# One-core vision tower: unused products in the last octet, one normalising instruction per tile, and two small set-ups moved

## The chip, the cores and the metric

The kernel runs on one core of a Trainium2 chip. The metric is the device time of one execution in microseconds. The engines are called PE (TensorE), DVE (VectorE), ACT (ScalarE), POOL (GpSimd) and SP (SyncE).

## What is computed

64 images are cut into 36 patches each and embedded into 192 channels; a selective state scan runs over all 2304 tokens; a layer norm follows, then a gated mixture of experts with a second layer norm. The change touches what lies between the scan and the experts.

```python
h = tok_ref(x, W, b, pos_emb)                  # patches @ W + b + pos
h = _layernorm(h + attn_ref(h, ...), axis=-1)  # attn_ref: the scan, 192 channels x 16 states
...
def _layernorm(x, axis=-1, eps=1e-05):
    m = jnp.mean(x, axis=axis, keepdims=True)
    v = jnp.var(x, axis=axis, keepdims=True)
    return (x - m) / jnp.sqrt(v + eps)
...
scores = softmax(einsum('td,ed->te', x, gate_w))          # 8 experts
w, idx = top 2 of the best 2 of 4 groups of (scores + gate_b)
out = sum over the 2 experts of w * expert_ffn(x) + shared_ffn(x)
h = _layernorm(h + out, axis=-1)
```

## The kernel before

Every engine has one program, written by hand; semaphores are the only link between them, and each engine works in the order in which its program stands.

**The octets.** The scan goes over 8 octets of 8 images (W = 296 columns each, one of 37 being a separator). `octet` on PE (L560) has 8 steps. In step m PE spreads u for a step ahead (`spread_u`, L472), and adds the states of step m-1 (`add_states`, L513), DVE multiplies, scans (L1100) and multiplies by C (L1112, tile `ch`), and POOL sums. The last octet has no next octet to prepare, so PE has little in it. There, in steps 5, 6 and 7 (`m >= STEPS - EARLY`), `to_tokens(0)`, `(1)` and `(2)` stand.

**From channels to tokens and back.** The 2304 tokens make 18 tiles of 128, taken in 9 pairs (PAIRS = 9, MT = 2). For pair b:

- PE, `to_tokens(b)` (L527, L528): turns the pair's channels into tokens, 128 channels from `res_low` and 64 from `res_high` per tile, into bank b % 3 of PSUM. EARLY = 3 banks, so pair b waits for the normalising of pair b-3 (`s_norm`).
- DVE, `statistics(b)` (L1195 to L1203): mean and variance of both tiles.
- POOL, `root(b)` (L987, L990): 1/sqrt and -mean/sqrt.
- ACT, `norm(b)` (recorded on L728, the line of the helper `fn`): writes `hn`, 192 channels and the last 64 of them a second time, two instructions a tile.
- PE, `to_channels(b)` (L539): four transposes of `hn`.
- ACT, `leading(b)`: the parts h_hi and tail_hi; DVE, `second_parts(b)` (L1208, L1210): h_lo and h_tail.
- PE, `logits_product(b)` (L549): five products with the gate weights `gate_r` (8 columns); ACT, `logits_out(b)`; PE, `logits_turned(b)` (L556).

PE's rounds after the last octet go to_channels(b), to_tokens(b+3), logits_product(b-1), logits_turned(b-2). These rounds are called the turning stage below. After the nine rounds the expert products follow (L664), beside which DVE picks the experts.

**Small set-ups.** DVE rounds the gate weights into `gate_r` (L1223, L1226) and sets the constant rows `comb_rows` to 1 (L1219) after the statistics of the first three pairs and ahead of `second_parts(0)`. `s_ones` counts the constant rows for SP and POOL. `warm` (L598) is an older helper: nine products of ones at the very start of the program.

Of the kernel before, what the change touches and what calls it, by code (L numbers as in the profile page):

```python
# [5 lines left out]
F32 = mybir.dt.float32  # L6
BF16 = mybir.dt.bfloat16
F32R = mybir.dt.float32r
ALU = mybir.AluOpType
ACT = mybir.ActivationFunctionType  # L10
# [3 lines left out]
IMAGES, PATCHES, D, STATES = 64, 36, 192, 16  # L14
D0, D1 = 128, 64
# [4 lines left out]
OCTS = IMAGES // OCT  # L20
# [7 lines left out]
MT = 2  # L28
PAIRS, MW = TILES // MT, MT * 128
EARLY = 3  # L30
# [46 lines left out]
def vit_tower(nc, patches, w_tok, vecs, pos, w_bc, w_dt, w_dtp, ident, pair_ident, bc_pick,  # L77
              gate_w, gate_b, below, w13_low, w13_tail, w13_rest, w2, out):
    with ExitStack() as ctx:
# [6 lines left out]
        psum = ctx.enter_context(nc.psum_tensor("psum", [128, 8, 512], F32))  # L86
# [12 lines left out]
        w_delta = sb("w_delta", [128, 2, 256])  # L99
        id_sb = sb("id_sb", [128, 128])  # L100
# [10 lines left out]
        ones_sb = sb("ones_sb", [128, 128])  # L111
# [4 lines left out]
        gate_w_sb = sb("gate_w_sb", [128, 2, EXPERTS])  # L116
# [8 lines left out]
        gate_r = sb("gate_r", [128, 4, EXPERTS], F32R)  # L125
# [7 lines left out]
        st6 = sb("st6", [128, PAIRS, MT, 6])  # L133
# [8 lines left out]
        res_high = sb("res_high", [128, OCTS * TOK])  # L142
# [3 lines left out]
        def of_expert(t, e):  # L146
            if e < CH:
                return t[:, e, :, 0:HID]
            c = (e - CH) * GRP
            return t[:, c:c + GRP, :, HID:128].rearrange("p s r i -> p r s i")  # L150

        def raw_expert(t, e):
            if e < CH:
                return t[:, e % GRP, :].rearrange("p (r i) -> p r i", i=HID)
            return t[:, e % GRP, :].rearrange("p (r s i) -> p r s i", s=GRP, i=SUBW)
# [40 lines left out]
        hn = sb("hn", [128, EARLY, MT, D + D1])  # L196
# [20 lines left out]
        comb_rows = sb("comb_rows", [NE, TOKENS])  # L217
# [18 lines left out]
        s_w1, s_w2, s_patch = sem("weights1_in"), sem("weights2_in"), [sem("patch_in0"), sem("patch_in1")]  # L236
# [5 lines left out]
        s_bc, s_bcact = sem("b_product"), sem("b_copied")  # L242
# [8 lines left out]
        s_gate, s_lg, s_lgs = sem("gate_weights_split"), sem("logits_product"), sem("logits_copied")  # L251
        s_ones, s_bias_in = sem("constant_rows_set"), sem("expert_biases_in")
# [23 lines left out]
        N_CONSTS, N_W1, N_W2 = 3, 4, 3  # L276
# [17 lines left out]
        def _(sp):  # L294
# [96 lines left out]
                sp.wait_ge(s_ot, t + 1)  # L391
                sp.dma_start(out_v[:, t:t + 1, :], ot[:, t % 2:t % 2 + 1, :]).then_inc(s_out[t % 2], 16)

            sp.wait_ge(s_ones, 1)
            sp.wait_ge(s_rowc, 1)
            rows_to_dram(0, FIRST)
            for b in range(2):
# [22 lines left out]
        def _(pe):  # L420
# [97 lines left out]
            def to_tokens(b):  # L518

                if b < EARLY:  # L520
                    pe.wait_ge(s_v, OCTS * STEPS)
                else:
                    pe.wait_ge(s_norm, b - EARLY + 1)
                pe.wait_ge(s_res, CREDIT + 2 * (((b + 1) * MW - 1) // TOK + 1))
                for k in range(MT):
                    cols, off = slice((b * MT + k) * 128, (b * MT + k + 1) * 128), k * D
                    nc.tensor.transpose(psum[:, b % EARLY, off:off + D0], res_low[:, cols], id_sb[:, :])  # L527
                    mm = nc.tensor.transpose(psum[:, b % EARLY, off + D0:off + D], res_high[0:D1, cols],  # L528
                                             id_sb[0:D1, 0:D1])
                mm.then_inc(s_rtr, 1)  # L530

            def to_channels(b):
# [27 lines left out]
            def octet(o, par, uses, next_states, next_tokens):  # L560

                for m in range(STEPS):
                    if m == 0:
                        c_product(o, par)
                    if m and (m + AHEAD < STEPS or next_states):
                        pe.wait_ge(s_v, o * STEPS + m + AHEAD)
                        if m + AHEAD in (STEPS, STEPS + 1):
                            pe.wait_ge(s_u, o * 2 + m + AHEAD - STEPS + 3)
                        spread_u((par + (m + AHEAD) // STEPS) % 2, (m + AHEAD) % STEPS)
                    if m == 1:  # L570
                        surplus(o, next_states)
                    if next_states and m in PROJECT_A:
                        project(o + 1, 1 - par, PROJECT_A[m])
                    if next_tokens and m in EMBED_A:
                        embed(o + 2, par, uses + 1, *EMBED_A[m])
                    if m:
                        add_states(o, par, m - 1)
                    if not next_states and m >= STEPS - EARLY:
                        to_tokens(m - (STEPS - EARLY))
                    if next_states and m in PROJECT_B:  # L580
                        project(o + 1, 1 - par, PROJECT_B[m])
                    if next_tokens and m in EMBED_B:
                        embed(o + 2, par, uses + 1, *EMBED_B[m])
                    if next_tokens and m == STEPS - 1:
                        project(o + 2, par, 0)
                if next_states:
                    pe.wait_ge(s_v, (o + 1) * STEPS + AHEAD)
                    spread_u(1 - par, AHEAD)
                add_states(o, par, STEPS - 1)


            PROJECT_A, PROJECT_B = {1: 2, 2: 3}, {}
            EMBED_A, EMBED_B = {4: (3, 5), 5: (7, 9), 6: (10, 12)}, {3: (0, 3), 4: (5, 7), 5: (9, 10)}
# [36 lines left out]
            with pe.Fori(0, LOOPED // 2) as o2:  # L630
                for par in range(2):
                    octet(o2 * 2 + par, par, o2, True, True)
            octet(OCTS - 2, 0, OCTS // 2 - 1, True, False)
            octet(OCTS - 1, 1, OCTS // 2 - 1, False, False)

            for b in range(PAIRS):
                to_channels(b)
# [88 lines left out]
        def _(act):  # L726
            def fn(out, in_, f, s=None, **kw):
                i = nc.scalar.activation(out, in_, f, **kw)  # L728
                return i.then_inc(s, 1) if s is not None else i
# [119 lines left out]
            def norm(b):  # L849
                act.wait_ge(s_nmr, b + 1)  # L850
                for k in range(MT):
                    own = dict(scale=rstd[:, b, k:k + 1], bias=nmr[:, b, k:k + 1])
                    fn(hn[:, b % EARLY, k, 0:D0], psum[:, b % EARLY, k * D:k * D + D0], ACT.Identity, None, **own)
                    i = fn(hn[:, b % EARLY, k, D0:].rearrange("p (c n) -> p c n", c=2),
                           psum[:, b % EARLY, k * D + D0:(k + 1) * D].unsqueeze(1).to_broadcast([128, 2, D1]),
                           ACT.Identity, None, **own)
                i.then_inc(s_norm, 1)

            def leading(b):
# [33 lines left out]
            def rows_copied(first, last):  # L893
# [5 lines left out]
                           psum[0:EXPERTS, 2 * slot + (at - first) // 4, 0:(end - at) * 128], ACT.Copy)  # L899
                i.then_inc(s_rowc, 1)  # L900

            act.wait_ge(s_bias_in, 16 * (CH + 2 * GRP))
            for b in range(BLOCKS):
                for c in range(CH):
# [10 lines left out]
        def _(pool):  # L915
# [87 lines left out]
            def out_rstd(t):  # L1003
                pool.wait_ge(s_ostat, t * 3 + 3)
                nc.gpsimd.tensor_tensor(orstd[:, t % 2:t % 2 + 1], oeps[:, t % 2:t % 2 + 1], minus_half[:, 0:1],
                                        ALU.pow).then_inc(s_orstd, 1)

            pool.wait_ge(s_gl, PAIRS)
            for par in range(2):
                nc.gpsimd.memset(share[par][HID:128, GRP:2 * GRP], 1.0).then_inc(s_ones, 1)  # L1010
# [10 lines left out]
        def _(dve):  # L1021
# [146 lines left out]
            for part in (1, 6):  # L1168
                states(0, 0, part)
                if part == 1:  # L1170
                    dve.wait_ge(s_raw, 32)
                    for e in range(GRP):
                        V.tensor_copy(of_expert(w_hi, e), raw_expert(first_low, e))
                        V.tensor_copy(of_expert(wt_hi, e), raw_expert(first_tail, e)).then_inc(s_whi, 1)
            for k in range(2):
                dve.wait_ge(s_emb, 3 + k)
                V.tensor_copy(xt[:, 1, k, :], psum[:, 7 - k, 0:W]).then_inc(s_xt, 1)
# [14 lines left out]
            def statistics(b):  # L1192
                dve.wait_ge(s_rtr, CREDIT + b + 1)
                for k in range(MT):
                    V.bn_stats(st6[:, b, k, :], psum[:, b % EARLY, k * D:(k + 1) * D]).then_inc(s_ln, 1)  # L1195
                dve.wait_ge(s_idle, CREDIT + b)
                dve.wait_ge(s_ln, b * (2 * MT + 1) + MT)
                V.memset(idle[0:1, 0:1], 0.0).then_inc(s_idle, 1)
                for k in range(MT):
                    V.bn_aggr(mv[:, b, k, :], st6[:, b, k, :]).then_inc(s_ln, 1)  # L1200
                dve.wait_ge(s_ln, b * (2 * MT + 1) + 2 * MT)
                V.tensor_scalar(minus_mean[:, b, :], mv[:, b, :, 0], -1.0, None, ALU.mult)
                V.tensor_scalar(mv_eps[:, b, :], mv[:, b, :, 1], 1e-5, None, ALU.add).then_inc(s_ln, 1)  # L1203
# [12 lines left out]

            V.tensor_copy(id_r[:, :], id_sb[:, :])
            V.tensor_copy(pair_r[:, :], pair_sb[:, :])
            V.memset(comb_rows[:, :], 1.0).then_inc(s_ones, 1)  # L1219

            dve.wait_ge(s_w2, 16 * N_W2)
            for k in range(2):
                V.tensor_copy(gate_r[:, 2 * k, :], gate_w_sb[:, k, :]).then_inc(s_gate, 1)  # L1223
            dve.wait_ge(s_gate, 2)
            for k in range(2):
                V.tensor_tensor(gate_r[:, 2 * k + 1, :], gate_w_sb[:, k, :], gate_r[:, 2 * k, :].bitcast(F32),  # L1226
                                ALU.subtract).then_inc(s_gate, 1)

            for b in range(PAIRS):
                second_parts(b)  # L1230
# [243 lines left out]
```

## Time and profile before

| what | value |
|---|---|
| times of 3 runs | 575.06, 577.39, 578.67 us (median 577.39) |
| the profiled execution | 577.92 us, its span 576.1 us |
| granted PE clock, mean | 0.903 |
| PE busy | 484.1 us (84%) |
| DVE busy | 469.5 us (81%) |
| ACT busy | 295.8 us (51%) |
| POOL busy | 219.8 us (38%) |

The span runs from the first to the last instruction; some 1.8 us of the execution's time lie around it. The granted clock is given as a share of 2.4 GHz, 0.50 being 1.2 GHz. All times of rows are microseconds from the span's start.

### The profile page before, as it was taken

What the parts mean: (1) busy time and instruction counts of PE and PEld (TensorE: products, weight loads), DVE (VectorE), ACT (ScalarE), POOL (GpSimd) and SP (SyncE); (2) the same over time, 40 slices, a digit from 0 to 9 for tenths busy, and PEclk for the clock granted to TensorE, in tenths of its full rate; (3) what the DMA queues carried; (4) which work ended last, traced back from release to release, by engine and by line L of the source; (5) the groups of instructions that cost most, each with busy time, mean ns of one, the idle gap of its engine ahead of it and who ended that gap; (6) DMA issues with size and microseconds to landing.
All of it is one profiled execution on the core that took longest, in us unless ns stands there. A gap on an engine that the chain in (4) does not pass through costs nothing.

```text
span 576.1 us, 7800 instructions
## 1 busy us (share of the span) xinstructions
PE 484.1 (84%) x2569; PEld 337.3 (59%) x2569; DVE 469.5 (81%) x763; ACT 295.8 (51%) x576; POOL 219.8 (38%) x187
## 2 busy tenths in 40 slices
PE   8678879778798787976485679978999999999994
PEld 6444334334343333433121256877999999999993
DVE  1648999999999999999999974699867677867773
ACT  1556677476774767748772076433243233333230
POOL 0414434544345443454495931104322222323222
PEclk9896999979999899999757555999999999999999
DMA  8136191661916619066193010007021120403000
GB/s 289 65 94 174 43 263 29 159 172 37 268 26 152 180 33 235 0 164 188 49 220 84 0 48 0 2 3 166 7 71 32 34 70 8 99 7 97 9 7 27
DMA packets 26943, 52.05 MB, mean 90 GB/s; under 512 B 7057, under 2 KB 16784, under 8 KB 26914
## 3 DMA queue, kind: packets, MB, share of 16 engines
q1 hardware_dynamic: 25986, 51.36, 34.9%
q10 hardware_dynamic: 928, 0.33, 0.2%
q8 instruction: 15, 0.25, 0.2%
q14 instruction: 14, 0.11, 0.1%
HBM read 47.93 MB, written 3.67 MB: 90 GB/s over the span
## 4 chain that ended last, share of the span: by engine, by line
PE 39%; DMA 15%; DVE 15%; ACT 13%; issue 9%; SPq 7%; POOL 1%; DVEq 0%; ACTq 0%; POOLq 0%
PE psum L664 21%; DMA abar<-lnd_rows 11%; PE psum L701 7%; SPq L320 4%; DVE h L1100 3%; DVE ch L1112 3%; DMA lnd_rows<-lnd 3%; SPq L327 3%; DVE v L1080 2%; ACT zr L728 2%; ACT abar L728 2%; ACT ze L728 2%; ACT L785 2%; PE psum L539 2%; PE psum L549 1%
## 5 line engine op out<-in xcount | busy, mean ns | idle before, releaser
L921 POOL TENSOR_TENSOR vsum<-v 128x888 f32<-128x888 f32 x63 | 108.1, 1715 | 152.5 <-DVE h L1100 142.2
L1100 DVE TENSOR_TENSOR_SCAN h<-abar,vsum 128x888 f32<-128x888 f32 x64 | 137.0, 2141 | 6.2
L728 ACT ACTIVATE abar<-abar,decay_bias 128x288 f32<-128x288 f32 x186 | 86.0, 526 | 61.6 <-DMA abar<-lnd_rows 61.4
L728 ACT ACTIVATE h<-psum,bias_sb 128x384 f32<-128x384 f32 (+1 forms) x84 | 48.8, 581 | 113.5 <-PE psum L664 113.5
L472 PE MATMUL psum<-u,spread 32*128 32x288 f32 x384 | 53.2, 491 | 42.5 <-DVE v L1080 21.8
L1298 DVE SCALAR_TENSOR_TENSOR prod<-psum,bias_sb,h 128x384 f32<-128x384 f32 (+1 forms) x84 | 51.5, 613 | 38.8 <-ACT h L728 38.5
L1080 DVE TENSOR_TENSOR v<-psum,b_rows 128x864 f32<-128x864 f32 x64 | 66.3, 1036 | 4.0 <-PE psum L472 3.9
L1112 DVE TENSOR_TENSOR ch<-h,psum 128x864 f32<-128x864 f32 x64 | 66.8, 1044 | 1.5 <-PE psum L489 0.8
L472 PEld LDWEIGHTS psum<-u,spread 32*128 32x128 f32 x384 | 21.2, 198 | 75.4 <-DVE v L1080 42.9
L664 PE MATMUL psum<-h_hi,w_hi 128*128 128x384 f32 (+1 forms) x168 | 59.2, 353 | 1.1 <-DVE prod L1298 1.1
L435 PE MATMUL psum<-patch_sb,w_tok_sb 128*128 128x296 f32 x192 | 60.1, 438 | 0.0
L664 PE MATMUL psum<-h_tail,wt_lo 128*128 128x384 f32 (+1 forms) x168 | 56.5, 336 | 0.0
L664 PE MATMUL psum<-h_hi,w_lo 128*128 128x384 f32 (+1 forms) x168 | 56.4, 336 | 0.0
L664 PE MATMUL psum<-h_tail,wt_hi 128*128 128x384 f32 (+1 forms) x168 | 56.4, 336 | 0.0
L664 PE MATMUL psum<-h_lo,w_hi 128*128 128x384 f32 (+1 forms) x168 | 56.4, 336 | 0.0
L513 PE MATMUL psum<-ch,gather 128*32 128x288 f32 x384 | 48.6, 458 | 8.5 <-DVE ch L1112 8.5
L701 PE MATMUL psum<-w_sb,g 128*128 128x192 f32 (+1 forms) x252 | 47.1, 340 | 2.7 <-POOL g L1001 2.7
L435 PEld LDWEIGHTS psum<-patch_sb,w_tok_sb 128*128 128x128 f32 x192 | 34.2, 193 | 22.9 <-issue 16.2
L1001 POOL TENSOR_TENSOR g<-g,res_low 128x384 f32<-128x384 f32 x18 | 18.9, 1063 | 66.9 <-DVE g L1321 35.7
L701 PEld LDWEIGHTS psum<-w_sb,g 128*128 128x128 f32 (+1 forms) x252 | 42.0, 196 | 2.8 <-POOL g L1001 2.8
L1001 POOL TENSOR_TENSOR g<-g,res_high 128x384 f32<-128x384 f32 x18 | 18.2, 1010 | 53.0 <-DVE g L1321 53.0
L664 PEld LDWEIGHTS psum<-h_hi,w_hi 128*128 128x128 f32 (+1 forms) x168 | 31.1, 185 | 2.6 <-DVE prod L1298 2.2
(199 smaller groups left out, 828.0 us busy)
## 6 DMA issues: line engine op xcount, KB each, us to landing
abar<-lnd_rows SPq DMA_DIRECT2D x62, 444.0 KB, 8.7
patch_sb<-in_patches_dram SPq DMA_DIRECT2D x7, 888.0 KB, 11.5
res_low<-comb_rows_out SPq DMA_DIRECT2D x3, 864.0 KB, 6.2
res_high<-comb_rows_out SPq DMA_DIRECT2D x3, 864.0 KB, 6.2
lnd_rows<-lnd SPq DMA_DIRECT2D x48, 37.0 KB
out_dram<-ot SPq DMA_DIRECT2D x18, 96.0 KB, 1.6
raw_low<-in_w_low_dram SPq DMA_DIRECT2D x2, 576.0 KB, 7.1
raw_tail<-in_w_tail_dram SPq DMA_DIRECT2D x2, 576.0 KB, 8.4
```

What stands on the lines that cost most here:

```text
L435: nc.tensor.matmul(bank(7 - half, 128, W), w_tok_sb[:, c, half * 128:half * 128 + 128], patch_sb[:, par, c, :], start=(c == 0), stop=False)
L472: mm = nc.tensor.matmul(images(bank(i, 128, W))[:, :, 1:], spread[rows, q, :], images(u[rows, par, k * W:(k + 1) * W])[:, :, 1:], start=Tr ...
L513: mm = nc.tensor.matmul(images(psum[r * 32:r * 32 + 32, b, 0:W])[:, :, 1:], gather[:, q, :], images(ch[:, m % 2, i, :])[:, :, 1:], start=F ...
L664: mm = nc.tensor.matmul(psum[0:n, bank_of, 0:BW], w[:, c, role, 0:n], x[:, cols], start=(i == 0), stop=(i == 4))
L701: mm = nc.tensor.matmul(psum[:, out_bank(t), 0:D], g[0:n, b % 2, c, j * 128:(j + 1) * 128], w2_sb[0:n, c, :], start=False, stop=(c == CH - ...
L728: i = nc.scalar.activation(out, in_, f, **kw)
L921: nc.gpsimd.tensor_tensor(vsum[:, m % 2], v[:, m % 2, 0:3 * W], v[:, m % 2, 1:3 * W + 1], ALU.add).then_inc(s_vs, 1)
L1001: nc.gpsimd.tensor_tensor(g[0:n, par, c, :], g[0:n, par, c, :], part, ALU.mult).then_inc(s_g, 1)
L1080: V.tensor_tensor(tokens_of(v[:, m % 2, 0:3 * W]), psum[:, 0:3, 0:W].rearrange("p i (n s) -> p i n s", s=SLOT)[:, :, :, 1:], images(b_rows ...
L1100: V.tensor_tensor_scan(f3(h[:, :, :]), f3(abar[:, m % AB]), vsum[:, m % 2], 0.0, ALU.mult, ALU.add).then_inc(s_h, 1)
L1112: V.tensor_tensor(tokens_of(f3(ch[:, m % 2])), tokens_of(f3(h[:, :, :])), images(psum[:, 3, 0:W])[:, :, 1:].unsqueeze(1) .to_broadcast([12 ...
L1298: V.scalar_tensor_tensor(out=prod[0:n, own, :], in0=psum[0:n, 2 * SLOTS[b, c, own][0], 0:BW], scalar=bias_sb[0:n, c, own:own + 1], in1=h3[ ...
```

## The change

Four edits.

1. PE: `warm_end(n)` issues n products of `ones_sb` with `w_delta` (256 columns, f32) into bank 7, whose results nobody reads: three after each `to_tokens` of the last octet, and seven behind the last octet. A wait on `s_bcact` ahead of the last octet guards bank 7.
2. PE and ACT: a tile's place in the bank grows from 192 to 256 columns. `to_tokens` turns the 64 high channels twice, so that `norm` is one instruction of 256 columns a tile in place of two of 128.
3. `comb_rows` is set by POOL behind its last `root`, no longer by DVE; `s_ones` counts 3 for SP, and ACT waits for 1 ahead of the experts.
4. DVE rounds the gate weights in the prologue, behind the first octet's `states(0, 0, 6)`.

```diff
-            sp.wait_ge(s_ones, 1)
+            sp.wait_ge(s_ones, 3)
...
                 for k in range(MT):
-                    cols, off = slice((b * MT + k) * 128, (b * MT + k + 1) * 128), k * D
+                    cols, off = slice((b * MT + k) * 128, (b * MT + k + 1) * 128), k * MW
                     nc.tensor.transpose(psum[:, b % EARLY, off:off + D0], res_low[:, cols], id_sb[:, :])
-                    mm = nc.tensor.transpose(psum[:, b % EARLY, off + D0:off + D], res_high[0:D1, cols],
-                                             id_sb[0:D1, 0:D1])
+                    for at in (off + D0, off + D):
+                        mm = nc.tensor.transpose(psum[:, b % EARLY, at:at + D1], res_high[0:D1, cols],
+                                                 id_sb[0:D1, 0:D1])
...
                         to_tokens(m - (STEPS - EARLY))
+                        warm_end(3)
...
+            def warm_end(n):
+                for _ in range(n):
+                    nc.tensor.matmul(bank(7, 128, 256), ones_sb[:, :], w_delta[:, 0, :], start=True, stop=True)
...
+            pe.wait_ge(s_bcact, OCTS)
             octet(OCTS - 1, 1, OCTS // 2 - 1, False, False)
+            warm_end(7)
...
-                    fn(hn[:, b % EARLY, k, 0:D0], psum[:, b % EARLY, k * D:k * D + D0], ACT.Identity, None, **own)
-                    i = fn(hn[:, b % EARLY, k, D0:].rearrange("p (c n) -> p c n", c=2),
-                           psum[:, b % EARLY, k * D + D0:(k + 1) * D].unsqueeze(1).to_broadcast([128, 2, D1]),
-                           ACT.Identity, None, **own)
+                    i = fn(hn[:, b % EARLY, k, :], psum[:, b % EARLY, k * MW:(k + 1) * MW], ACT.Identity, None, **own)
...
+            act.wait_ge(s_ones, 1)
             act.wait_ge(s_bias_in, 16 * (CH + 2 * GRP))
...
+            nc.gpsimd.memset(comb_rows[:, :], 1.0).then_inc(s_ones, 1)
             pool.wait_ge(s_gl, PAIRS)
...
+            dve.wait_ge(s_w2, 16 * N_W2)
+            for k in range(2):
+                V.tensor_copy(gate_r[:, 2 * k, :], gate_w_sb[:, k, :]).then_inc(s_gate, 1)
+            dve.wait_ge(s_gate, 2)
...
-            V.memset(comb_rows[:, :], 1.0).then_inc(s_ones, 1)
```

On PE, the end of the last octet and the start of the turning stage, before. L513 are the states of a step, L527 and L528 to_tokens, L539 to_channels.

```order
L513 MATMUL psum<-ch,gather 32x8x36 x3
L527 MATMUL psum<-id_sb,res_low 128x128
L528 MATMUL psum<-id_sb,res_high 128x64
L527 MATMUL psum<-id_sb,res_low 128x128
L528 MATMUL psum<-id_sb,res_high 128x64
L513 MATMUL psum<-ch,gather 32x8x36 x3
L539 MATMUL psum<-id_sb,hn 128x128 x4
```

The same place now (L529 is the line of L528 before, L540 that of L539, L596 is warm_end).

```order
L513 MATMUL psum<-ch,gather 32x8x36 x3
L527 MATMUL psum<-id_sb,res_low 128x128
L529 MATMUL psum<-id_sb,res_high 128x64 x2
L527 MATMUL psum<-id_sb,res_low 128x128
L529 MATMUL psum<-id_sb,res_high 128x64 x2
L596 MATMUL psum<-w_delta,ones_sb 128x256 x3
L513 MATMUL psum<-ch,gather 32x8x36 x3
L596 MATMUL psum<-w_delta,ones_sb 128x256 x7
L540 MATMUL psum<-id_sb,hn 128x128 x4
```

Three products stand ahead of the states of the next step, seven ahead of the first to_channels, and each to_tokens has two transposes more.

## Rows read from the trace of the kernel before

**Rows 1.** Busy time by stretch (columns: stretch, length, PE, PEld, DVE, ACT, POOL, PEclk, DMA, GB/s)

```profile
317.40:330.70 13.30, 8.34 (x36) 2.95 (x36) 12.70 (x10) 0.00 (x0) 13.30 (x8) 0.50 0.00 0
...
331.30:334.36 3.06, 0.00 (x0) 0.00 (x0) 2.60 (x20) 2.26 (x7) 2.07 (x5) 0.50 0.15 37
334.36:357.94 23.58, 23.58 (x97) 14.95 (x97) 14.04 (x61) 16.29 (x51) 5.96 (x14) 0.50 0.10 25
...
357.94:362.87 4.93, 3.96 (x29) 2.44 (x28) 1.62 (x4) 2.97 (x10) 0.00 (x0) 0.96 0.00 0
```

**Rows 2.** Timeline of PE, one round of the turning stage at 1.2 GHz (start, duration)

```profile
343.57 1.11 PE L539 MATMUL psum<-id_sb,hn 128*128 128x128 f32 x4
344.48 0.42 PE L527 MATMUL psum<-id_sb,res_low 128*128 128x128 f32 x1
344.83 0.37 PE L528 MATMUL psum<-id_sb,res_high 64*128 64x64 f32 x1
345.13 0.47 PE L527 MATMUL psum<-id_sb,res_low 128*128 128x128 f32 x1
...
345.82 0.59 PE L549 MATMUL psum<-h_hi,gate_r 128*8 128x256 f32 x2
...
346.99 0.38 PE L556 MATMUL psum<-id_sb,logits 8*128 8x8 f32 x2
347.30 1.11 PE L539 MATMUL psum<-id_sb,hn 128*128 128x128 f32 x4
```

**Rows 3.** Timeline of PE, the end of the turning stage at 2.4 GHz

```profile
360.14 0.40 PE L549 MATMUL psum<-h_hi,gate_r 128*8 128x256 f32 x2 [0.39 <-DVE h_tail L1210]
...
360.82 0.28 PE L556 MATMUL psum<-id_sb,logits 8*128 8x8 f32 x2
361.44 0.40 PE L549 MATMUL psum<-h_hi,gate_r 128*8 128x256 f32 x2 [0.34 <-DVE h_tail L1210]
```

**Rows 4.** Timeline of PE, the last steps of the last octet

```profile
326.50 1.18 PE L513 MATMUL psum<-ch,gather 128*32 128x288 f32 x6 [1.69 <-DVE ch L1112]
327.62 0.48 PE L527 MATMUL psum<-id_sb,res_low 128*128 128x128 f32 x1
...
330.12 1.18 PE L513 MATMUL psum<-ch,gather 128*32 128x288 f32 x6 [1.03 <-DVE ch L1112]
334.36 1.11 PE L539 MATMUL psum<-id_sb,hn 128*128 128x128 f32 x4 [3.07 <-ACT hn L728]
```

**Rows 5.** Busy time by stretch, around changes of the clock (columns as in rows 1)

```profile
358.40:361.70 3.30, 2.58 (x21) 1.59 (x20) 1.62 (x4) 2.14 (x7) 0.00 (x0) 1.00 0.00 0
...
382.30:385.60 3.30, 1.37 (x11) 1.28 (x12) 3.06 (x12) 1.10 (x3) 0.00 (x0) 1.00 0.00 0
...
399.30:402.70 3.40, 0.68 (x4) 0.68 (x5) 3.30 (x5) 0.84 (x2) 3.40 (x4) 1.00 0.17 38
...
310.60:313.90 3.30, 3.30 (x13) 0.99 (x10) 3.30 (x3) 2.59 (x6) 1.35 (x1) 0.50 0.24 2
```

**Rows 6.** Timeline of PE, six f32 products of 296 columns at 2.4 GHz

```profile
29.71 3.15 PE L435 MATMUL psum<-patch_sb,w_tok_sb 128*128 128x296 f32 x12
32.70 0.66 PE L441 MATMUL psum<-pos_sb,id_sb 128*128 128x296 f32 x2
```

**Rows 7.** Timeline of DVE: the set-ups, and two pairs in a row

```profile
334.66 1.98 DVE L1219 MEMSET comb_rows<- 9x2304 f32 x1 [0.41 <-issue]
...
337.65 0.62 DVE L1195 BATCH_NORM_STATS2 st<-psum 128x6 f32<-128x192 f32 x2
...
339.56 0.62 DVE L1195 BATCH_NORM_STATS2 st<-psum 128x6 f32<-128x192 f32 x2
```

**Rows 8.** Timeline of ACT: the normalising of a pair, and a copy of 256 columns

```profile
343.65 1.46 ACT L728 ACTIVATE hn<-psum,nmr,rstd 128x128 f32<-128x128 f32 x4
345.02 0.36 ACT L728 ACTIVATE h_hi<-psum 128x256 fp32r<-128x256 f32 x1
```

**Rows 9.** Timeline of POOL: the last root's second part, and the first of two settings of constant rows

```profile
355.98 0.20 POOL L990 TENSOR_TENSOR nmr<-minus_mean,rstd 128x2 f32<-128x2 f32 x1
363.00 1.05 POOL L1010 MEMSET res_low<- 32x1152 f32 x1 [6.82 <-PE psum L556]
```

**Rows 10.** Timeline of DVE in the prologue, where the gate weights are rounded now

```profile
26.59 1.57 DVE L1069 TENSOR_TENSOR dl<-dl,rs 128x592 f32<-128x592 f32 x1
29.91 0.47 DVE L1177 COPY xt<-psum 128x296 f32<-128x296 f32 x1 [1.76 <-PE psum L441]
```

More of the change, by code:

```diff
@@ L1174, in _ @@
                         V.tensor_copy(of_expert(wt_hi, e), raw_expert(first_tail, e)).then_inc(s_whi, 1)
+            dve.wait_ge(s_w2, 16 * N_W2)
+            for k in range(2):
+                V.tensor_copy(gate_r[:, 2 * k, :], gate_w_sb[:, k, :]).then_inc(s_gate, 1)
+            dve.wait_ge(s_gate, 2)
+            for k in range(2):
+                V.tensor_tensor(gate_r[:, 2 * k + 1, :], gate_w_sb[:, k, :], gate_r[:, 2 * k, :].bitcast(F32),
+                                ALU.subtract).then_inc(s_gate, 1)
             for k in range(2):
@@ L1194, in statistics @@
                 for k in range(MT):
-                    V.bn_stats(st6[:, b, k, :], psum[:, b % EARLY, k * D:(k + 1) * D]).then_inc(s_ln, 1)
+                    V.bn_stats(st6[:, b, k, :], psum[:, b % EARLY, k * MW:k * MW + D]).then_inc(s_ln, 1)
                 dve.wait_ge(s_idle, CREDIT + b)
@@ L1218, in _ @@
             V.tensor_copy(pair_r[:, :], pair_sb[:, :])
-            V.memset(comb_rows[:, :], 1.0).then_inc(s_ones, 1)
[L1221 to L1227, printed above, removed]
             for b in range(PAIRS):
```

## The prediction

> **What bounds the kernel now.** I read the stage table first, since the change touches only the last octet and the turning stage. In [rows 1] the reader is to see three things. In the last octet (317.4 to 330.7) DVE is busy 12.70 of 13.30 us and PE 8.34: DVE sets the pace there, PE waits. Then comes a gap of 3.06 us in which PE does nothing, while statistics, root and normalising of the first pairs run. Then, from 334.36 to 357.94, PE is busy in all of 23.58 us, DVE in 14.04, ACT in 16.29, POOL in 5.96: PE is the bound of the turning stage, and its clock stands at 0.50, which is 1.2 GHz, all that time. Only for the last 4.93 us is it 2.4 GHz (0.96 in the row), and PE then has small waits. The whole stage takes 28.51 us, and what follows (the first expert products and DVE's choice of experts) starts with its end, so a microsecond saved here is a microsecond of the kernel.
>
> Next I read PE's timeline. One round at 1.2 GHz takes 347.30 - 343.57 = 3.73 us, without idle time [rows 2]: to_channels 0.91, to_tokens 1.34 (344.48 to 345.82), logits 1.17, the turned logits 0.31. At 2.4 GHz the five logits products take 360.82 - 360.14 = 0.68 us [rows 3] in place of 1.17. So the price of the low clock is about half of 23.58 us, and the question of this change is whether the clock is high in the stage.
>
> **Part 1, the unused products.** Six f32 products of 296 columns take 32.70 - 29.71 = 2.99 us at 2.4 GHz [rows 6], 0.498 each. For 256 columns that is 0.43 us, and 0.86 at 1.2 GHz. Three of them are 1.3 or 2.6 us, seven 3.0 or 6.0.
>
> In the last octet the states of a step take 327.62 - 326.50 = 1.12 us at 1.2 GHz and to_tokens 1.34; before both PE waited 1.69 us for `ch` [rows 4]. A step is some 4 us long. With the two extra transposes (below, 0.6 at 1.2 GHz) and three products a step's work on PE is 1.12 + 1.34 + 0.6 + 2.6 = 5.7 us at 1.2 GHz, more than a step, and 2.9 us at 2.4 GHz, less than one. So the first step with products runs over by 1.5 us or more, with PE busy without a break, mostly in full-width products. In [rows 5] a stretch in which PE was busy all of its 3.30 us at 1.2 GHz (310.6 to 313.9) is followed by 2.4 GHz. I expect the clock to rise during step 6, after which PE catches up: DVE's next steps need the states of two steps before, so an overrun of one step reaches nobody. If it rises a step later, the last states come some 1.3 us late. I charge 0.8 us for this, between 0 and 1.5.
>
> Behind the octet, seven products at 2.4 GHz (3.0 us) fill the gap of 3.06 us that PE idles away [rows 1, 4]; at that clock they delay nothing. Queued behind them is the first to_channels, and all rounds behind it.
>
> **What the high clock gives.** The 23.58 us at 1.2 GHz become 11.8. The 4.93 us at the end stay. Two more transposes per pair, for the six pairs that are turned in this stage: a small transpose takes 345.13 - 344.83 = 0.30 us at 1.2 GHz [rows 2]; none stands in the trace at 2.4 GHz, so its cost lies between 0 (hidden beside its neighbours) and 0.30; I take half, 0.15, as all of the work on PE follows the clock, so 12 x 0.15 = 1.8 us. Sum: 11.8 + 1.8 + 4.9 = 18.5 us, 10.0 less than 28.51. Such rounds are no longer free of waits: in [rows 3] PE waits 0.34 and 0.39 us a round at this clock. For nine rounds I take 0.2 each, 1.8 us (between 0 and 3.5). Left: 8.2 us.
>
> Would another engine take over? A full round is then about 0.46 + 0.67 + 0.30 + 0.68 + 0.2 = 2.3 us on PE. DVE needs 339.56 - 337.65 = 1.91 us a pair when it runs without a pause [rows 7]. ACT needs 1.37 (343.65 to 345.02) for the normalising of a pair [rows 8], and two copies and the logits behind it, some 2.2 in all. So PE stays the bound, but closely.
>
> **Part 2, one normalising instruction per tile.** Four instructions of 128 columns take 1.37 us, 0.34 each, while a copy of 256 columns takes 0.36 [rows 8]. One of 256 with scale and bias costs between 0.27 and 0.69 (twice the old one); I take 0.45, the nearer to a copy, so 0.9 a pair in place of 1.37. ACT then has 1.7 us a round. At 1.2 GHz this is hidden behind PE and gives nothing; at 2.4 GHz it keeps ACT below PE. Ahead of the first to_channels it is on the path: 0.5 us earlier, though the seven products end only then, so I count 0.1. With the 0.8 of the octet the sum is -8.2 - 0.1 + 0.8 = -7.5 us.
>
> **Part 3, the constant rows.** DVE loses 1.98 us at 334.66 [rows 7], which delays the second parts of pair 0. PE was busy with other work meanwhile, so at 1.2 GHz it was hidden; at 2.4 GHz it would show as up to 1 us, and its going is part of why I allow only 0.2 us of waits a round. On POOL, 1152 columns take 1.05 us [rows 9], so 2304 take about 2.1. They stand behind the last root, ended at 356.2, and ahead of work that waited until 363.00: 6.8 us of cover. If the stage shrinks by 8 us both ends move together. Cost nothing. The new waits of SP and ACT on `s_ones` are met long before their turn; behind SP's stands the first rows_to_dram, which waits for the chosen experts anyway.
>
> **Part 4, the gate weights.** Four small DVE instructions, some 0.6 us, go where DVE idles 1.76 us (28.16 to 29.91) [rows 10]; nothing else is delayed. If that cover were gone, 0.6 us.
>
> **Against the profiled execution.** 577.92 - 7.5 = 570.4; it was 0.5 above the median of 577.39, so 570 beside the runs shown.
>
> **Rivals.** (a) *The clock falls inside the stage.* At full clock the logits products are 0.68 us of a 2.3 us round, the rest are transposes. For this rival: from 334.36 to 357.94 PE was busy without a break with transposes and a third of products, and the clock did not rise in 23.58 us [rows 1]. Against it: the stretch 358.4 to 361.7, the same kind of work, kept 2.4 GHz with PE busy 2.58 of 3.30 us, and 382.3 to 385.6 kept it with 1.37 of 3.30; it fell behind 399.3 to 402.7, where PE was busy 0.68 of 3.40 [rows 5]. If it falls after the first two rounds, four rounds take 3.73 + 0.6 = 4.3 us: 3.5 + 17.2 + the last three rounds as before (8.1) = 28.8, against 28.51, and the time is 577 to 578; falling later, it is between 571 and 577. The rule that speaks for it: the Trainium skill ("TensorE: Matmul & The Clock Gate", section "Part 4: PE-mode transpose") says that transposes do not count as activity for the clock; the trace agrees for the rise, as the 23.58 us show, and by it the time would be that of this rival, 577. (b) *The chain between the engines sets the round.* to_channels, h_hi and tail_hi on ACT, second parts on DVE, then logits: if rounds settle at 3.0 us by this latency, six rounds give back 4 us more: 574. For it: the waits on `h_tail` in [rows 3]; against: the logits of a pair come a round later. (c) *Slower: the clock does not rise in the last octet.* Then each step's 5.7 us against some 4 makes the last states 5 us late, the seven products take 6.0 us against a gap of 3.06 (3 us), and twelve transposes at 0.30 cost 3.6: +11.6, so 589. It decides when the first stretch of unbroken products fails to raise the clock; [rows 5] speak against it. A rise in the gap alone (the seven products at 1.2 GHz, then 2.4 GHz) would cost about 8 and give 8: no change.
>
> **How the numbers follow.** Forecast 0.50, at 567 to 573; (a) 0.30, at 571 to 578; (b) 0.12, at 573 to 575; (c) 0.08, from 579 to 589. One per cent, about what a measurement of this kernel can tell from no change, is 5.8 us: below 571.6 is faster, above 583.2 slower. Faster: 0.50 x 0.8, plus 0.07 of (a) = 0.47. Slower: most of (c), 0.06. Same: 0.47. The low end is 10.0 + 0.5 saved with no waits, 567; the high end takes in all of (a), 578.5; that leaves out (c) and little else.
>
> **What would show each step.** Right: granted clock 1.00 from about 325 on through the whole turning stage; rounds of 2.3 to 2.5 us; first to_channels within 0.5 us of 334.4; the stage 20 to 21 us long; normalising in two instructions of about 0.45 us; nothing moved before 300 us. Wrong: a clock of 0.50 in the middle of the stage (a); rounds at full clock with waits near 0.7 us on `h_tail` or `hn` (b); the last L513 of the octet after 332 us (c).

## The result, and the profile after

The changed kernel takes 572.87 us (median of 17 runs, 569.06 to 577.48), the kernel before 578.29 us in the same comparison (17 runs, 575.06 to 580.40). The ratio is 0.9906, 95% interval 0.9881 to 0.9931: 5.4 us faster, 0.94%. The forecast was 570 and 7.5 us. The profiled execution took 569.57 us, 8.35 less than that of before.

The ratios here and below leave out executions more than 1.5% above the fastest of the same kernel, while the medians take in all.

The stage table of the changed kernel, cut at its own events (columns as in [rows 1]). The rows are: the last octet until the clock rose, the rest of it, the seven products, the turning stage up to where the clock fell, the fall, and the whole stage.

```profile
317.64:324.47 6.83, 5.64 (x21) 3.04 (x24) 6.53 (x5) 0.00 (x0) 6.83 (x5) 0.50 0.00 0
324.47:331.30 6.83, 6.83 (x43) 3.85 (x42) 6.50 (x9) 0.00 (x0) 6.67 (x4) 1.00 0.00 1
331.30:334.47 3.17, 3.17 (x17) 2.72 (x15) 2.63 (x20) 2.24 (x6) 2.15 (x5) 1.00 0.13 32
334.47:351.78 17.31, 16.15 (x117) 11.03 (x116) 11.63 (x56) 13.90 (x39) 7.52 (x15) 1.00 0.15 34
351.78:355.19 3.41, 3.17 (x15) 1.81 (x16) 1.63 (x4) 1.24 (x4) 0.31 (x1) 0.50 0.02 5
334.47:356.19 21.72, 20.07 (x137) 13.24 (x135) 13.26 (x60) 15.51 (x43) 7.83 (x15) 0.92 0.12 28
```

The reader sees the clock at 0.50 up to 324.47, then 1.00, through the seven products and on for 17.31 us of the stage. It answers to [rows 1], where 23.58 us stood at 0.50. The stage is 21.72 us long, not 28.51: 6.8 us. The other 1.6 us of the 8.35 lie behind the stage: before, it takes 213.23 us from 362.87 to the end, after 211.61 from 356.19. The kernel before had a fall of the clock there, at 402.7, in this one execution; in its second trace the same part takes 211.61 us, so these 1.6 us are not counted for the change. Ahead of the place where the clock fell (351.78) PE had waited twice, as the next rows show.

PE's timeline of the changed kernel (start, duration): the seven products, one round, and the waits of the last rounds.

```profile
329.24 1.56 PE L596 MATMUL psum<-w_delta,ones_sb 128*128 128x256 f32 x6
330.73 0.69 PE L513 MATMUL psum<-ch,gather 128*32 128x288 f32 x6
331.35 3.29 PE L596 MATMUL psum<-w_delta,ones_sb 128*128 128x256 f32 x14
334.47 0.60 PE L540 MATMUL psum<-id_sb,hn 128*128 128x128 f32 x4
...
342.67 0.66 PE L540 MATMUL psum<-id_sb,hn 128*128 128x128 f32 x4
343.17 0.27 PE L527 MATMUL psum<-id_sb,res_low 128*128 128x128 f32 x1
343.37 0.33 PE L529 MATMUL psum<-id_sb,res_high 64*128 64x64 f32 x2
343.63 0.33 PE L527 MATMUL psum<-id_sb,res_low 128*128 128x128 f32 x1
...
344.16 0.40 PE L550 MATMUL psum<-h_hi,gate_r 128*8 128x256 f32 x2
...
344.83 0.28 PE L557 MATMUL psum<-id_sb,logits 8*128 8x8 f32 x2
345.05 0.66 PE L540 MATMUL psum<-id_sb,hn 128*128 128x128 f32 x4
...
349.35 0.66 PE L540 MATMUL psum<-id_sb,hn 128*128 128x128 f32 x4 [0.42 <-ACT hn L736]
350.74 0.40 PE L550 MATMUL psum<-h_hi,gate_r 128*8 128x256 f32 x2 [0.74 <-DVE h_tail L1224]
```

A full round takes 345.05 - 342.67 = 2.38 us, without a wait, where [rows 2] show 3.73. The first to_channels starts at 334.47, in [rows 4] at 334.36: the seven products (3.1 us) fit into the gap. From the states of the first step with products (318.82, before 318.42) to those of the last step (330.73, before 330.12) it is 11.91 us against 11.70, so the octet itself was delayed by 0.2 us in this execution. A second execution of the same kernel, shown under the experiments, was delayed by 2.2 us.

ACT, POOL and the prologue's DVE of the changed kernel (timelines):

```profile
338.89 1.02 ACT L736 ACTIVATE hn<-psum,nmr,rstd 128x256 f32<-128x256 f32 x2 [0.35 <-POOL nmr L996]
339.80 0.38 ACT L736 ACTIVATE h_hi<-psum 128x256 fp32r<-128x256 f32 x1
```

```profile
350.08 2.01 POOL L1014 MEMSET comb_rows<- 9x2304 f32 x1
356.32 1.06 POOL L1017 MEMSET res_low<- 32x1152 f32 x1 [4.22 <-PE psum L557]
```

```profile
28.21 1.04 DVE L1184 CAST gate_r<-gate_w_sb 128x8 fp32r<-128x8 f32 x2
29.28 0.92 DVE L1187 TENSOR_TENSOR gate_r<-gate_w_sb,gate_r 128x8 fp32r<-128x8 f32 x2
30.13 0.45 DVE L1191 COPY xt<-psum 128x296 f32<-128x296 f32 x1
```

The normalising of a pair takes 0.91 us (338.89 to 339.80), in [rows 8] 1.37. The constant rows take POOL 2.01 us and end 4.22 us before POOL is needed. The four gate instructions take 1.9 us in the prologue, and the copy behind them starts at 30.13 instead of 29.91 [rows 10].

### The profile page after: what moved, and what is told of

The parts are those of the page before. It is cut to its first block, busy times and chain, and to the rows that moved or that the text cites. A ratio compares the mean times of both kernels' runs of the same rounds, so it can differ in the third digit from the quotient of the medians.

```text
span 567.8 us, 7882 instructions
## 1 busy us (share of the span) xinstructions
PE 480.1 (85%) x2619; PEld 337.2 (59%) x2619; DVE 468.7 (83%) x762; ACT 292.2 (51%) x558; POOL 221.6 (39%) x188
## 4 chain that ended last, share of the span: by engine, by line
PE 35%; DVE 19%; DMA 14%; ACT 14%; issue 10%; SPq 6%; POOL 1%; DVEq 0%; ACTq 0%; POOLq 0%
PE psum L672 20%; DMA abar<-lnd_rows 11%; PE psum L709 6%; SPq L320 4%; DMA lnd_rows<-lnd 3%; DVE v L1087 3%; SPq L327 3%; DVE ch L1119 3%; ACT zr L736 2%; DVE prod L1304 2%; ACT abar L736 2%; DVE h L1107 2%; ACT ze L736 2%; PE psum L596 2%; ACT L773 2%
## 5 line engine op out<-in xcount | busy, mean ns | idle before, releaser
L513 PE MATMUL psum<-ch,gather 128*32 128x288 f32 x384 | 47.3, 447 | 4.7 <-DVE ch L1119 4.6
L709 PE MATMUL psum<-w_sb,g 128*128 128x192 f32 (+1 forms) x252 | 45.7, 332 | 1.5 <-POOL g L1007 1.4
L709 PEld LDWEIGHTS psum<-w_sb,g 128*128 128x128 f32 (+1 forms) x252 | 40.6, 190 | 1.9 <-POOL g L1007 1.9
```

The lines of the kernel that those rows point to most:

```text
L513: mm = nc.tensor.matmul(images(psum[r * 32:r * 32 + 32, b, 0:W])[:, :, 1:], gather[:, q, :], images(ch[:, m % 2, i, :])[:, :, 1:], start=F ...
L709: mm = nc.tensor.matmul(psum[:, out_bank(t), 0:D], g[0:n, b % 2, c, j * 128:(j + 1) * 128], w2_sb[0:n, c, :], start=False, stop=(c == CH - ...
```

## The experiments

Each kernel was compared with the kernel before on its own chip; the runs of before had medians of 578.96 (first four), 579.03 (next four) and 577.78 us (last four). So two kernels of different groups are compared by their ratios, not by their medians. The recorded ratio differs from the quotient of the medians by up to 0.003 (0.9889 against 0.9917 for the products at the next gap), which is a measure of how finely it can be read. `A` stands for the changed kernel.

**The products alone.** The kernel before, with these lines:

```diff
                         to_tokens(m - (STEPS - EARLY))
+                        warm_end(3)
...
+            pe.wait_ge(s_bcact, OCTS)
             octet(OCTS - 1, 1, OCTS // 2 - 1, False, False)
+            warm_end(7)
```

> The kernel before with the unused products alone (three after each to_tokens of the last octet, seven behind it); nothing else changed. Theory (the products raise the clock and hold it, the rest is small): the turning stage at 2.4 GHz, 21 to 23 us long; 0.985 to 0.995 of the kernel before. Rival (the gain is that of fewer ACT and DVE instructions): 0.998 to 1.005, the stage still 27 us or more.

Measured: 575.93 us (12 runs), ratio 0.9932 (0.9898 to 0.9967). Its stage in busy time:

```profile
335.01:358.78 23.77, 18.56 (x123) 11.99 (x123) 15.67 (x65) 18.87 (x59) 5.94 (x14) 1.00 0.09 24
```

The stage is at 2.4 GHz throughout, as the theory said, but 23.77 us long, where it expected 21 to 23. PE is busy only 18.56 of it, less than ACT (18.87): with the clock alone, PE waits for the chain that ACT stands in.

**No products.** A without `warm_end(3)` and `warm_end(7)`.

> The changed kernel without its unused products; the single normalising instruction, the doubled transposes and both moves stay. Theory: the stage stays at 1.2 GHz and each of the six turned pairs costs 0.27 us more on PE, so 1.5 to 3 us slower than the kernel before: 1.002 to 1.006. Rival (the other edits bring the gain): 0.99 to 0.995 as the changed kernel.

Measured: 579.38 us (12 runs), ratio 1.0001 (0.9966 to 1.0037). Without the products the other edits bring nothing beyond the interval, some 2 us either way; the smaller of the losses that I expected is inside it. The profiled execution showed something that the kernel before had not:

```profile
332.88:340.80 7.92, 7.92 (x33) 5.39 (x33) 4.10 (x22) 4.96 (x13) 2.67 (x7) 0.50 0.28 72
340.80:356.79 15.99, 14.12 (x104) 9.37 (x103) 9.84 (x42) 10.71 (x31) 5.48 (x9) 1.00 0.01 3
356.79:400.00 43.21, 38.13 (x201) 36.17 (x200) 36.19 (x85) 16.58 (x31) 9.71 (x9) 0.92 0.26 57
```

The clock rose inside the stage without any unused product, after 7.92 us of it, and that execution took 574.41, 5.0 us under its kernel's median. Its stage is 23.91 us long (332.88 to 356.79). So the traces of one kernel differ in where the clock rises.

**Seven only.** A without the three products per step.

> The changed kernel with only the seven products behind the last octet; the three per step are gone. Theory (the clock has to be up before the gap): the seven start at 1.2 GHz, take up to 6.0 us against a gap of 3.06, and the clock rises under them: first to_channels 1 to 3 us late, then 2.4 GHz; net 3 to 6 us saved, 0.990 to 0.995. Rival (products of the octet alone matter): the stage at 1.2 GHz, 1.006 to 1.012.

Measured: 572.66 us (10 runs), ratio 0.9915 (0.9882 to 0.9947), not to be told from A. The seven products and the stage:

```profile
331.30:336.91 5.61, 5.61 (x18) 4.50 (x15) 2.32 (x17) 2.74 (x6) 2.71 (x6) 0.55 0.25 67
336.91:357.81 20.90, 18.83 (x137) 12.65 (x135) 13.25 (x60) 15.01 (x41) 7.27 (x13) 1.00 0.07 16
```

They run at 1.2 GHz all but the end (0.55), take 5.6 us instead of 3.1, and the stage starts 2.4 us later than in A's first trace (336.91 against 334.47); behind them it is at 1.00 to its end. A too can start so late (336.45 in its second trace, below), so that the two kernels' ratios are alike is no surprise.

**Three only.** A without the seven behind the octet.

> The changed kernel with the three products per step of the last octet, without the seven behind it. Theory (the gap of 3.06 us must be filled): the clock is at 2.4 GHz by step 6 and falls at or soon behind the gap, and the stage then stays at 1.2 GHz as it has no products to raise it: 0.998 to 1.006, the stage 25 us or more. Rival (once up, it holds over the gap): 0.985 to 0.993 and a stage of 22 us.

Measured: 578.12 us (12 runs), ratio 0.9994 (0.9965 to 1.0022): no gain clear of the interval. Its profiled execution (571.04, the lowest of the 12) doesn't look like that:

```profile
331.03:333.77 2.74, 0.69 (x8) 0.15 (x7) 2.39 (x19) 1.72 (x4) 1.80 (x4) 1.00 0.08 20
333.77:354.99 21.22, 19.01 (x136) 12.71 (x136) 13.62 (x64) 15.83 (x43) 8.18 (x16) 1.00 0.12 31
```

Here the clock held over the gap and through the stage. The median did not gain so. That the clock falls behind the gap in most executions is what the theory says, but no trace of such an execution was taken: that the seven products are needed is shown by the ratios, and how the stage runs without them in the median execution is not shown.

**A product in each round.** A with this at the end of each round of the turning stage (`warm_at` writes another part of bank 7):

```diff
                 if b >= 2:
                     logits_turned(b - 2)
+                warm_at(1)
```

> The changed kernel with one more unused product (256 columns, 0.43 us at 2.4 GHz) at the end of each round of the turning stage. Theory (what is missing between the 8.2 us of the profiled execution and the 5.4 us of the medians is that the clock falls inside the stage in some executions): the spread shrinks, no execution above 576, mean clock 0.93 or more in all; six rounds cost 0.43 each, so the median is 571 to 574 and the highest close to it: 0.986 to 0.992. Rival (the clock does not fall there; the spread comes from the octets): the same spread as the changed kernel and 2.6 us more, 0.993 to 0.997.

Measured: 576.24 us (11 runs, 574.20 to 578.70), ratio 0.9946 (0.9920 to 0.9973). The spread shrank from 8.4 us (A, 17 runs) to 4.5, partly with fewer runs, but several executions lie above 576 and the mean clock fell to 0.917 in one. The ratio is the rival's, the smaller spread is not: neither expectation is met in full. The ratio is 0.0040 above that of A, 2.3 us, and its stage is 2.3 us longer than the 20.9 of A's undisturbed ones (`334.90:358.12`, 23.22 us), so the products in the rounds cost what they take. That the clock's fall inside the stage makes the spread of A is not shown.

**Products in the last three rounds.** The same with `if b >= PAIRS - 3: warm_at(2)`.

> The changed kernel with two more unused products at the end of each of the last three rounds of the turning stage, where PE waits 0.4 to 0.7 us a round and where the clock fell for 3.4 us in the profiled execution. Theory (small waits at the end are worth filling): 0 to 1.5 us faster than the changed kernel, 0.988 to 0.991 of the kernel before. Rival (0.86 us of products a round is more than the waits): 0 to 1 us slower, 0.991 to 0.993.

Measured: 573.50 us (6 runs), ratio 0.9897 (0.9855 to 0.9940). Not to be told from A.

**Products at the next gap.** A with `warm_at(4)` ahead of `residual(0)`, where PE waits for POOL's `g`.

> The changed kernel with four more unused products ahead of the first output tile's products, where PE waits 1.4 to 2.7 us for POOL. Theory (the same trick holds the clock at the next gap, where the kernel before lost 1.7 us by a fall at 402.7): 0.5 to 1.5 us faster than the changed kernel, 0.988 to 0.990. Rival (the fall there is rare, and the products reach over the gap): the same as the changed kernel or up to 0.5 us slower, 0.990 to 0.992.

Measured: 574.22 us (6 runs), ratio 0.9889 (0.9846 to 0.9932). Not to be told from A either.

**Two normalising instructions.** A with part 2 undone.

```diff
-                    for at in (off + D0, off + D):
-                        mm = nc.tensor.transpose(psum[:, b % EARLY, at:at + D1], ...)
+                    mm = nc.tensor.transpose(psum[:, b % EARLY, off + D0:off + D], ...)
...
-                    i = fn(hn[:, b % EARLY, k, :], ...)
+                    fn(hn[:, b % EARLY, k, 0:D0], ...)
+                    i = fn(hn[:, b % EARLY, k, D0:]..., ...)
```

> The changed kernel with part 2 undone: two normalising instructions a tile, one transpose of the high channels, 192 columns a tile; the products and both moves stay. Theory (at 2.4 GHz ACT would be near PE's pace): PE saves 0.26 us a pair in six pairs, ACT needs 0.3 to 0.5 more; the two about cancel: 0.989 to 0.993, equal to the changed kernel. Rival (the single instruction carries a gain of its own): 0.993 to 0.996.

Measured: 576.68 us (12 runs), ratio 0.9948 (0.9920 to 0.9976). It is inside the rival's range, 0.0042 above A (2.4 us); its interval overlaps that of A. PE and ACT in its stage:

```profile
341.73 0.66 PE L539 MATMUL psum<-id_sb,hn 128*128 128x128 f32 x4 [0.82 <-ACT hn L735]
342.22 0.27 PE L527 MATMUL psum<-id_sb,res_low 128*128 128x128 f32 x1
342.43 0.27 PE L528 MATMUL psum<-id_sb,res_high 64*128 64x64 f32 x1
342.63 0.33 PE L527 MATMUL psum<-id_sb,res_low 128*128 128x128 f32 x1
...
344.02 0.66 PE L539 MATMUL psum<-id_sb,hn 128*128 128x128 f32 x4
...
346.90 0.66 PE L539 MATMUL psum<-id_sb,hn 128*128 128x128 f32 x4 [0.54 <-ACT hn L735]
```

```profile
345.34 1.50 ACT L735 ACTIVATE hn<-psum,nmr,rstd 128x128 f32<-128x128 f32 x4 [0.74 <-POOL nmr L998]
346.72 0.39 ACT L735 ACTIVATE h_hi<-psum 128x256 fp32r<-128x256 f32 x1
```

Every second round PE waits for the normalising (0.82, 0.54), and two rounds take 346.90 - 341.73 = 5.17 us, 2.58 each, against 2.38 in A. Its stage is 23.12 us (335.17 to 358.29) with PE busy 18.57. So at the high clock the second instruction costs a visible wait, while without the products (`no_products`) leaving it out gained nothing clear of the interval. Between this stage (23.12 us) and that of the products alone (23.77) stand parts 3 and 4: in the latter PE waited 0.70 us for `h_tail` ahead of the first logits, at 338.53, here not. That is the price of the constant rows at the high clock that the prediction put at up to 1 us, in one trace each; the ratios (0.9948 and 0.9932) do not show it. The two small transposes also show: one takes 0.20 us (342.43 to 342.63) at 2.4 GHz, two take 0.26 in A (343.37 to 343.63).

**Second and third traces.** The kernel before once more, and A twice more, unchanged.

> The kernel before, unchanged, for a second trace. Theory (how long the turning stage runs at 1.2 GHz differs between executions of one kernel, so the first trace showed the dearest case): the clock rises at another place of the stage, and the stage is shorter than 28.5 us, 24 to 28. Rival (the whole stage at 1.2 GHz is the rule): 28 to 29 us, the clock up only at its end.

> The changed kernel, unchanged, for a second trace. Theory: the clock can fall inside the stage in some executions; the stage is 21 us where it doesn't and 23 to 27 where it does. Rival (it holds always): 21 to 22 us in each trace.

> The changed kernel once more, for a third trace; expected as the second.

Measured: 577.72 for the kernel before, 570.75 and 571.63 for A. The kernel before again first, to where the clock rose and to the end of its stage; then A's second trace, then A's third.

```profile
335.74:360.00 24.26, 24.26 (x99) 15.37 (x100) 14.05 (x61) 16.96 (x52) 5.96 (x14) 0.50 0.09 24
335.74:364.29 28.55, 27.67 (x124) 17.41 (x124) 15.67 (x65) 19.26 (x59) 5.96 (x14) 0.58 0.08 20
```

```profile
336.45:357.34 20.89, 18.80 (x137) 12.66 (x135) 13.27 (x60) 14.98 (x41) 7.25 (x13) 1.00 0.11 29
357.34:568.90 211.56, 197.05 (x1166) 192.53 (x1164) 157.27 (x390) 70.40 (x133) 55.13 (x62) 0.99 0.17 44
```

```profile
334.01:354.90 20.89, 18.80 (x137) 12.66 (x135) 13.26 (x61) 15.61 (x43) 8.00 (x15) 1.00 0.11 29
354.90:569.80 214.90, 199.79 (x1166) 195.89 (x1164) 157.03 (x390) 70.25 (x133) 55.37 (x62) 0.97 0.17 43
395.00:398.40 3.40, 3.40 (x13) 3.40 (x12) 3.30 (x6) 0.00 (x0) 2.34 (x3) 0.50 0.00 0
555.50:558.90 3.40, 3.40 (x13) 3.40 (x13) 0.00 (x0) 0.00 (x0) 0.19 (x1) 0.50 0.09 29
```

Before, the stage was 28.5 us twice, in A 21.7, 20.9 and 20.9. The theory that the first trace of before showed the dearest case falls for these two; inside the stage A's clock held in all three but for the one short fall near the end.

But the second trace of A differs ahead of the stage. Its last octet in busy time, then PE's states of the last two steps, the seven products and the first to_channels:

```profile
319.40:329.40 10.00, 10.00 (x33) 5.74 (x30) 9.64 (x5) 0.00 (x0) 10.00 (x6) 0.50 0.00 1
333.33:336.45 3.12, 3.12 (x17) 2.71 (x15) 0.78 (x8) 2.63 (x6) 1.39 (x4) 1.00 0.14 34
```

```profile
329.45 0.79 PE L513 MATMUL psum<-ch,gather 128*32 128x288 f32 x6
...
332.71 0.69 PE L513 MATMUL psum<-ch,gather 128*32 128x288 f32 x6
333.33 3.29 PE L596 MATMUL psum<-w_delta,ones_sb 128*128 128x256 f32 x14
336.45 0.60 PE L540 MATMUL psum<-id_sb,hn 128*128 128x128 f32 x4
```

PE was busy for 10.00 us without a break, with six of the unused products in it, and the clock stayed at 0.50; it rose only with the states at 329.45. Two steps ran at the low clock instead of one. The first step with products began at 318.79, as in the first trace, but the last states stand at 332.71, 13.92 us later where the kernel before needs 11.70: the octet is 2.2 us late, and the first to_channels starts at 336.45 instead of 334.47.

A's third trace shows a third place where time goes: behind the stage it needs 214.90 us, the second 211.56, and the 3.3 us between them go with two falls of the clock among the expert products, some 1.7 each. Such falls are not bound to the change: the kernel before had one at 402.7, and over all fourteen traces this part takes 211.5 to 211.8 us in seven and 213.2 to 216.1 in the other seven, whatever the kernel.

**Seven, and the next gap.** A without the three products per step, with the four at the next gap.

> The changed kernel without the three products per step, with the seven behind the octet, and with four ahead of the first output tile's products. Theory (the three give nothing once the seven are there, and the four hold the clock at the next gap): 0.988 to 0.991. Rival (the three matter after all in most executions): 0.992 to 0.996.

Measured: 575.00 us (10 runs), ratio 0.9937 (0.9903 to 0.9970). By this run the rival is nearer; by `seven_only` the theory was. The two ratios' intervals overlap (0.9903 to 0.9947). The stage of its profiled execution, and what follows it:

```profile
336.08:356.95 20.87, 18.79 (x136) 12.64 (x134) 13.25 (x60) 14.97 (x41) 7.25 (x13) 1.00 0.10 24
356.95:573.00 216.05, 201.51 (x1174) 196.91 (x1172) 157.29 (x390) 70.34 (x133) 54.72 (x62) 0.98 0.17 43
```

The stage is as short as A's without the three products. What this execution lost lies behind the stage, where it takes 4.5 us more than the 211.5 of `seven_only`: the clock fell twice there, and the four products, which take 1.8 us, came after the second fall had begun. So this trace does not speak for the three products, and against the four it is one trace; whether the three are worth anything in the medians stays open.

## Why the prediction came out as it did

The direction, the mechanism and the place were right: PE bound at 1.2 GHz in the turning stage, the clock raised ahead of it, rounds of 2.38 us (2.3 to 2.5 expected), a stage of 20.9 to 21.7 (20 to 21). The first to_channels was on time in two of three traces. 572.87 lies in the range and 2.9 us above the forecast. That the stage came out so near is in part luck: it was forecast as 11.8 + 1.8 + 4.9 + 1.8 = 20.3 us, and one term was 2.3 us too small while two were too large by 1.8 together. Step by step:

- *The clock rises during step 6, charge 0.8 us.* It rose at 324.47 in the first trace, at the start of step 6, and the charge was 0.2. In the second it rose a step later, at 329.45, and the last states came 2.2 us late, where the prediction had put 1.3 for this case and 1.5 as the most. In the third nothing was lost (11.72 us against 11.70). But the step was not what the gain hangs on: with the seven alone the ratio is 0.9915. And the estimate that a rise in the gap alone would cost about 8 and give 8 concerned three per step at 1.2 GHz; without the three it costs 2.5 (5.6 us in place of 3.1) and gives 7.6 (28.5 to 20.9).
- *Seven products fill the gap.* Right, 3.1 us. They are the part that carries the gain: without them 0.9994.
- *23.58 us at 1.2 GHz become 11.8.* They did not halve; this is the term that was most mis-sized. PE is busy for 18.80 us of a stage at 1.00; without 0.7 for the new transposes and the 3.96 that already ran at 2.4 GHz before, 14.1 are left, 2.3 more than 11.8. The round shows it: to_channels goes from 0.91 to 0.50 us, the logits from 1.17 to 0.67, the turned logits from 0.31 to 0.22, and to_tokens from 1.34 to 0.86 (0.99 with its two new transposes). The prediction's own round of 2.3 us had the logits at 0.68, but its sum did not go by it.
- *Twelve transposes at 0.15, 1.8 us.* Measured 0.06 each, 0.7 us: mis-sized, 1.1 too dear.
- *Waits of 0.2 us a round, 1.8 us.* The six full rounds have none; they all stand in the last three (0.42, 0.74, 0.24 and 0.25 in the first trace, 20.89 - 18.80 = 2.1 us in all in the second and third). The 4.93 us of the end already held 1.0 us of them, so the sum counted 2.8, 0.7 too much.
- *The stage: 8.2 us saved.* 28.51 and 28.55 before, 21.72, 20.89 and 20.89 after, a mean of 7.4.
- *Part 2 gives 0.1 us.* The prediction said that at 2.4 GHz it keeps ACT below PE, and priced only its start. It is worth 2.2 us of the stage (23.12 without it, 20.89 with it, both at 1.00 throughout), and 0.9906 against 0.9948 in the ratios (0.0042, 2.4 us, with overlapping intervals). I had set ACT's 2.2 us a round before against PE's 2.3 and counted only instructions; the waits come from the chain from POOL's root through ACT to PE. Rival (b) was this chain, and part 2 is what keeps it away.
- *Part 3 costs nothing.* Right: cover of 4.2 us. *Part 4, 0.6 us hidden in 1.76.* It took 1.9 us, which outruns the cover: the next copy came 0.2 us late. POOL worked on the weights at the same time; that this slowed the four is not shown. Whether the 0.2 us reach the end cannot be told: the first step with products stands at 318.42 and 319.79 in the traces before, at 318.82, 318.79 and 318.54 after.
- *Rival (a), the clock falls inside the stage.* In three traces it fell once, at 351.78, for 3.4 us, where PE had waited 0.42 and 0.74 us. The Trainium skill ("TensorE: Matmul & The Clock Gate", section "Part 4: PE-mode transpose") says transposes do not count for the clock. In the kernel before the rise agrees with it: 24.26 us of unbroken work, mostly transposes, at 0.50. In `no_products` it does not: the clock rose after 7.92 us of nearly the same work, with the doubled transposes. Once the clock is up, rounds with 0.67 us of products in 2.38 kept it here, so the rule did not lead to this rival's time.

What stays open is the 2 us between the traces and the medians: the traces give 577.8 before and 570.7 after (means of two and three), 7.2 us, the medians 5.4. A's executions go from 569.06 us at a mean clock of 0.936 to 577.48 at 0.920. That is some 18 us more at 1.2 GHz (2 x 0.016 x 573), so the clock goes with the spread. A's three traces lost time to the clock in three different places: 0.8 us by the fall in the stage, 2.0 by the late start of it, 3.3 behind it. Without these losses all three would have taken 568.3 to 568.8 us; an execution with two of them is near the median. This is an estimate from three traces, and no execution near the median was traced.

## What to carry to other kernels

Look at the granted clock stage by stage before you count instructions: a stage in which PE is busy all the time may be at half clock, and then a few products in the gap ahead of it can do more than any edit to it. Once the clock is up, read the round again, since the next engine (here ACT, behind POOL) is then at PE's pace, and edits that were worth nothing before begin to count. One profiled execution does not stand for the median when the clock moves: take more runs, and more traces, before a per cent is believed.

## What the runs showed that was not expected

- 24 us of unbroken transposes and eight-column products did not raise the clock in the two traces before, yet in an execution of nearly the same rounds (`no_products`) it rose after 7.92 us.
- A gap of 2.05 us with PE idle did not lower the clock in the trace of `three_only`; PE's waits of 0.42 and 0.74 us ahead of 351.78 came before a fall in A and did not in its two other traces.
- In A's second trace 10.00 us of unbroken work did not raise the clock, though six unused products of 128x256 were in it; in its first trace the clock rose after 5.65 us of the same work.
- Profiled executions of the changed kernels were mostly at the low end of their runs, four of the ten compared being the lowest (571.04 against a median of 578.12 for `three_only`).
- Four tiny DVE instructions, 95 to 167 ns each at their old place, took 1.9 us in the prologue.
